# Attention block, one core: 18 of 40 probability units a head transposed in 32x32 blocks by VectorE and regrouped by DMA instead of by TensorE

**Profiler page.** How to read it: one execution, slowest core, us unless ns; L and a number is a source line. 1 busy time by engine, 2 the same in 40 slices (tenths; PEclk the granted TensorE clock), 3 DMA queues, 4 the chain that set the end, 5 groups by cost and what they waited for, 6 DMA issues and landing times. The chain is left out here.

```text
span 1221.1 us, 24102 instructions
## 1 busy us (share of the span) xinstructions
PE 1156.9 (95%) x7354; PEld 908.9 (74%) x7354; DVE 853.8 (70%) x1957; ACT 740.7 (61%) x1920; POOL 589.0 (48%) x511
## 2 busy tenths in 40 slices
PE   4859999999999999999999999999999999599997
PEld 4737777777777777777777777777777776387886
DVE  3878676767676767777776767777767685476654
ACT  2636676767676767676666666666667665254221
POOL 2446474747475657575657565665656540100000
PEclk8779999999999999999999999999999999799999
DMA  9220010101010000000000101010101010740001
GB/s 266 75 72 1 2 35 0 35 0 34 4 31 17 17 17 17 17 17 17 17 22 13 35 0 35 0 35 0 35 0 35 0 35 1 224 155 1 18 18 35
DMA packets 23163, 42.39 MB, mean 35 GB/s; under 512 B 5920, under 2 KB 15776, under 8 KB 20704
## 3 DMA queue, kind: packets, MB, share of 16 engines
q1 hardware_dynamic: 22496, 39.16, 12.0%
q0 software_dynamic: 640, 2.88, 0.9%
HBM read 31.42 MB, written 10.62 MB: 34 GB/s over the span
## 5 line engine op out<-in xcount | busy, mean ns | idle before, releaser
L991 ACT ACTIVATE prob<-scores,nm 128x512 f32<-128x512 f32 (+3 forms) x640 | 394.3, 622 | 98.1 <-DVE nm L918 84.3
L915 DVE TENSOR_REDUCE mx<-scores 128x1 f32<-128x512 f32 (+1 forms) x576 | 348.9, 619 | 72.7 <-PE scores L854 62.4
L877 PE MATMUL work<-ident,prob 128*128 128x128 f32 x2176 | 325.9, 275 | 1.0 <-ACT pt L1007 0.7
L877 PEld LDWEIGHTS work<-ident,prob 128*128 128x128 f32 x2176 | 261.2, 141 | 74.4 <-issue 32.8
L927 DVE COPY pt<-work 128x384 f32<-128x384 f32 (+2 forms) x320 | 193.7, 605 | 141.5 <-PE work L877 140.9
L852 PE MATMUL scores<-k_hi,q_hi 128*128 128x512 f32 (+3 forms) x640 | 269.2, 421 | 8.8 <-DVE q_lo L797 7.9
L865 PE MATMUL work<-pt,vals 128*64 128x256 f32 (+3 forms) x2016 | 268.8, 401 | 0.9 <-DVE pt L927 0.9
L854 PE MATMUL scores<-k_hi,q_lo 128*128 128x512 f32 (+3 forms) x640 | 232.7, 364 | 0.0
L853 PE MATMUL scores<-k_lo,q_hi 128*128 128x512 f32 (+3 forms) x640 | 231.4, 361 | 0.0
L785 POOL TENSOR_TENSOR yc<-y,cosr 64x512 f32<-64x512 f32 x60 | 76.9, 1281 | 308.3 <-ACT y L1016 308.3
L865 PEld LDWEIGHTS work<-pt,vals 128*64 128x64 f32 x2016 | 142.3, 137 | 109.1 <-issue 64.3
(11 more groups left out here) (199 smaller groups left out, 1255.5 us busy)
## 6 DMA issues: line engine op xcount, KB each, us to landing
cosr<-rl_scratch SPq DMA_DIRECT2D x16, 512.0 KB, 4.7
ot_scratch<-sinr SPq DMA_DIRECT2D x16, 512.0 KB, 4.2
ot<-ot_scratch SPq DMA_DIRECT2D x16, 512.0 KB, 10.3
xs<-in_L_attn_x_dram SPq DMA_DIRECT2D x4, 512.0 KB, 15.1
xn<-in_L_attn_W_o_dram SPq DMA_DIRECT2D x1, 2048.0 KB, 9.4
x<-in_L_attn_x_dram SPq DMA_DIRECT2D x1, 2048.0 KB, 12.4
out_dram<-res SPq DMA_DIRECT2D x4, 512.0 KB, 2.9
z<-in_L_attn_W_dq_nope_dram POOLq DMA_DIRECT2D x1, 1024.0 KB, 7.4
```

The source lines that it names most:

```text
L877: ins = pe.transpose(wbank[BANK[("t", v)]][:, k * P:(k + 1) * P], prob[:, v % SBANKS, k * P:(k + 1) * P], ident[:, :])
L915: dve.tensor_reduce(mx[:, i, k:k + 1], b, AX_X, ALU.max).then_inc(unit_max, 1)
L991: act.activation(prob[:, v % SBANKS, 0:n], sbank[v % SBANKS][:, 0:n], ACT.Exp, bias=nm[:, i:i + 1], accum_out=lsum[:, i, k:k + 1]).then_in ...
```

**Timings so far.**

| | before |
|---|---|
| time, median of 3 | 1223.04 us |
| profiled execution: time, span | 1222.91 us, 1221.1 us |
| granted TensorE clock, mean | 0.975 |
| first and last head's normalizers transposed at | 154.1 us and 1036.4 us |

**Reference program.**

```python
def rmsnorm(x, scale):
    var = jnp.mean(jnp.square(x), axis=-1, keepdims=True)
    return x * jax.lax.rsqrt(var + EPS) * scale
...
norm_q = rmsnorm(x @ W_cq, q_scale)                       # S = 2048, H = 256, QR = 128
q_nope = (norm_q @ W_dq_nope).reshape(B, S, NH, NOPE)     # 16 heads, NOPE = 128
q_rope = (norm_q @ W_dq_rope).reshape(B, S, NH, ROPE)     # ROPE = 64
norm_kv = rmsnorm(x @ W_ckv, kv_scale)                    # KVR = 64
k_nope = (norm_kv @ W_dk_nope).reshape(B, S, NH, NOPE)
value = (norm_kv @ W_dv).reshape(B, S, NH, VD)            # VD = 128
k_rope = (x @ W_krope).reshape(B, S, 1, ROPE)
...
scores = jnp.einsum('bhqd,bhkd->bhqk', query, key) * scale
scores = jnp.where(causal[None, None, :, :], scores, -1000000000.0)
attn = jax.nn.softmax(scores, axis=-1)
out = jnp.einsum('bhqk,bhkd->bhqd', attn, value)
out = out.transpose(0, 2, 1, 3).reshape(B, S, NH * VD)
return out @ W_o
...
h = _layernorm(x, axis=-1) * (1 + ca) + sa
x = x + ga * _L0_attn_ref(h, ...)
h = _layernorm(x, axis=-1) * (1 + cb) + sb
x = x + gb * _L0_ffn_ref(h, ...)                          # quantized gate, up, down; HID = 704
```

**Change tried.** A unit whose key blocks fall in the first 4 (groups 1 and 2) or 8 (groups 3 to 5) key tiles of its group is no longer sent through TensorE: VectorE transposes its 128x512 in 32x32 blocks into `blocked`, and when a set of such units is complete, 16 DMAs move the blocks between quarters of the partitions into `pt`, in pieces of 384 bytes (3 query tiles) or 256 bytes (2). There are 18 such units a head, 72 of 136 key blocks, and 80 DMAs. The other 22 units go the old way, 14 copied by ScalarE and 8 by VectorE. The value product waits for the DMAs and reads these key tiles in runs of 32 columns; key tiles go to the two halves of the array so that the columns are balanced. The lags and leads are set anew: the loop starts 9 steps in instead of 6, and each value product comes later. `zeros` becomes one column read with stride 0, and the scratch tiles share space.

```diff
 SBANKS = 5
 WBANKS = 3
 
-LEAD_S = {1: [6], 2: [7, 4], 3: [5, 6, 6], 4: [6, 6, 6, 7]}
-LEAD_M = {1: [5], 2: [6, 6], 3: [5, 6, 5], 4: [6, 6, 6, 5]}
-LEAD_E = {1: [3], 2: [4, 2], 3: [1, 3, 3], 4: [3, 4, 2, 4]}
-MAXIMA_LAST = {3: [1], 4: [1, 3]}
+LEAD_S = {1: [7], 2: [7, 3], 3: [5, 6, 6], 4: [5, 6, 6, 7]}
+LEAD_M = {1: [6], 2: [5, 5], 3: [5, 3, 5], 4: [6, 6, 6, 5]}
+LEAD_E = {1: [4], 2: [4, 2], 3: [1, 3, 3], 4: [2, 6, 1, 3]}
+MAXIMA_LAST = {3: [1], 4: [0], 1: []}
 assert NU % SBANKS == 0
 
 
 
 
-START = 6
-QP_AFTER = {9: 0, 18: 1, 25: 2, 38: 3}
+START = 9
+QP_AFTER = {12: 0, 20: 1, 29: 2, 37: 3}
 DVE_CHUNKS = 2
 GROUPS = [(0, 4), (4, 3), (7, 3), (10, 2), (12, 2), (14, 2)]
 NG = len(GROUPS)
-PV_BEFORE = {7: 0, 13: 1, 23: 2, 30: 3, 35: 4, 41: 5}
-LOW_AT = {7: 0, 13: 1, 23: 2, 30: 3, 35: 4, 41: 5}
-TAKE_AT = {7: 0, 12: 1, 23: 2, 30: 3, 35: 4, 41: 5}
+PV_BEFORE = {10: 0, 19: 1, 26: 2, 31: 3, 40: 4, 48: 5}
+LOW_AT = {10: 0, 19: 1, 26: 2, 31: 3, 40: 4, 48: 5}
+TAKE_AT = {10: 0, 19: 1, 26: 2, 33: 3, 41: 4, 48: 5}
+SETS = {1: 4, 2: 4, 3: 8, 4: 8, 5: 8}
+SLOTS = 2
+LANDING = 16 * 16
+STORE_BEHIND = 1
+ACT_MOVES = [1, 2, 4, 7, 9, 10, 11, 12, 14, 16, 17, 18, 19, 20]
 PT_COLS = [max((t + n) * n for t, n in GROUPS[b::2]) * P for b in range(2)]
 assert NG % 2 == 0
...
+def group_of_tile(i):
+
+    return next(n for n, (t, k) in enumerate(GROUPS) if t <= i < t + k)
+
+
 def blocks_of(i):
 
-    each, more = divmod(i + 1, UNITS[i])
-    return [each + (k < more) for k in range(UNITS[i])]
+    shared = SETS.get(group_of_tile(i), 0)
+    whole = shared // TPC
+    each, more = divmod(i + 1 - shared, UNITS[i] - whole)
+    return [TPC] * whole + [each + (k < more) for k in range(UNITS[i] - whole)]
...
+def by_dma(v):
+
+    return BLOCK0[v % NU] < SETS.get(group_of(v) % NG, 0)
+
+
+def first_in_set(v):
+
+    return by_dma(v) and v % NU == FIRST[GROUPS[group_of(v) % NG][0]]
+
+
+def shuffles(v):
+
+    return sum(1 for w in range(v + 1) if by_dma(w))
+
+
+def turns(v):
+
+    return sum(1 for w in range(v + 1) if not by_dma(w))
...
+SET_UNITS = {n: [v for v in range(NU) if by_dma(v) and group_of(v) == n] for n in SETS}
+SLOT = {n: k % SLOTS for k, n in enumerate(SETS)}
+SET_COLS = max(SETS[n] * GROUPS[n][1] * P for n in SETS)
+
+
+def set_before(n):
+
+    same = [m for m in SETS if SLOT[m] == SLOT[n]]
+    return same[same.index(n) - 1]
+
+
+def by_act(v):
+
+    return (turns(v) - 1) % NTURN in ACT_MOVES
...
+def halves(n):
+
+    full, tiles = GROUPS[n]
+    load, half = [0, 0], []
+    for j in range(full + tiles):
+        half.append(0 if load[0] <= load[1] else 1)
+        load[half[-1]] += tiles - max(0, j - full)
+    return half
...
-        uses.append(("t", v))
+        if not by_dma(v):
+            uses.append(("t", v))
...
+        def shuffle_slot(n):
+
+            k = GROUPS[n][1]
+            return blocked[:, SLOT[n], 0:SETS[n] * k * P].rearrange("p (j b r q) -> p j b r q", b=TPC, r=k, q=P // TPC)
+
+        def regrouped(n):
+
+            k = GROUPS[n][1]
+            return probs(n)[:, 0:SETS[n], :].rearrange("p j (b x) -> p j b x", b=TPC)
...
         def wait_moved(eng, h, v):
 
-            eng.wait_ge((even_moved, odd_moved)[v % 2], after(h, NU // 2, v // 2 + 1))
+            act = by_act(v)
+            eng.wait_ge(act_moved if act else dve_moved, after(h, moves(NU - 1, act), moves(v, act)))
 
         def low_from(c):
 
@@ -855,15 +935,21 @@
 
             def values(h, n, at_end=False):
 
-                last = group_units(n)[1]
+                full, tiles = GROUPS[n]
                 bank_free(h, ("o", n), at_end)
-                wait_moved(pe, h, last - 1)
-                wait_moved(pe, h, last)
-                full, tiles = GROUPS[n]
-                for j in range(full + tiles):
+                for act in (True, False):
+                    wait_moved(pe, h, group_moves(n, act)[-1])
+                if n in SETS:
+                    pe.wait_ge(landed[n], after(h, LANDING, LANDING))
+                half = halves(n)
+                first, stop = [half.index(a) for a in range(2)], [full + tiles - 1 - half[::-1].index(a) for a in range(2)]
+                for j, a in enumerate(half):
                     q0 = max(0, j - full) * P
-                    ins = pe.matmul(outputs(n)[j % 2 * KVR:(j % 2 + 1) * KVR, q0:tiles * P], vals[:, j, :],
-                                    probs(n)[:, j, q0:tiles * P], start=(j < 2), stop=(j >= full + tiles - 2))
+                    src = probs(n)[:, j, q0:tiles * P]
+                    if j < SETS.get(n, 0):
+                        src = src.rearrange("p (b r q) -> p r b q", b=TPC, r=tiles)
+                    ins = pe.matmul(outputs(n)[a * KVR:(a + 1) * KVR, q0:tiles * P], vals[:, j, :], src,
+                                    start=(j in first), stop=(j in stop))
                 ins.then_inc(pv_done, 1)
 
             def step(h, v, last=False):
@@ -871,12 +957,13 @@
                     values(h, PV_BEFORE[v], last)
                 if last and v >= NU:
                     return
-                pe.wait_ge(exp_done, after(h, NU, v + 1))
-                bank_free(h, ("t", v), last)
-                for k in range(width(v) // P):
-                    ins = pe.transpose(wbank[BANK[("t", v)]][:, k * P:(k + 1) * P],
-                                       prob[:, v % SBANKS, k * P:(k + 1) * P], ident[:, :])
-                ins.then_inc(turned, 1)
+                if not by_dma(v):
+                    pe.wait_ge(exp_done, after(h, NU, v + 1))
+                    bank_free(h, ("t", v), last)
+                    for k in range(width(v) // P):
+                        ins = pe.transpose(wbank[BANK[("t", v)]][:, k * P:(k + 1) * P],
+                                           prob[:, v % SBANKS, k * P:(k + 1) * P], ident[:, :])
+                    ins.then_inc(turned, 1)
                 for n in ahead(LEAD_S, v, last):
...
-            def move_odd(h, v):
-                if v % 2 == 0:
-                    return
-                dve.wait_ge(turned, after(h, NU, v + 1))
-                if first_in_group(v):
-                    dve.wait_ge(pv_done, after(h, NG, group_of(v) + 1))
-                dve.tensor_copy(transposed(v), turned_bank(v)).then_inc(odd_moved, 1)
+            def move(h, v):
+                if by_dma(v):
+                    n, n_h = group_of(v) % NG, v // NU
+                    if first_in_set(v) and set_before(n) < n:
+                        dve.wait_ge(landed[set_before(n)], after(h, LANDING, LANDING * (n_h + 1)))
+                    elif first_in_set(v) and n_h:
+                        dve.wait_ge(landed[set_before(n)], after(h, LANDING, LANDING * n_h))
+                    dve.wait_ge(exp_done, after(h, NU, v + 1))
+                    j0, i = BLOCK0[v % NU], TILE_OF[v % NU]
+                    dve.transpose(shuffle_slot(n)[:, j0:j0 + TPC, :, i - GROUPS[n][0], :].rearrange("p j b q -> p (j b) q"),
+                                  prob[:, v % SBANKS, :].rearrange("p (b q) -> p b q", q=P // TPC)).then_inc(shuffled, 1)
+                elif not by_act(v):
+                    dve.wait_ge(turned, after(h, NTURN, turns(v)))
+                    if first_move(v):
+                        dve.wait_ge(pv_done, after(h, NG, group_of(v) + 1))
+                    dve.tensor_copy(transposed(v), turned_bank(v)).then_inc(dve_moved, 1)
 
             def take_outputs(h, n):
                 dve.wait_ge(on_ready, after(h, NC, chunk_behind(n) + 1))
@@ -933,7 +1029,7 @@
                 if q0:
                     dve.tensor_copy(to[:, 0:q0], outputs(n)[0:KVR, 0:q0])
                 cols = slice(q0, GROUPS[n][1] * P)
-                dve.tensor_tensor(to[:, cols], outputs(n)[0:KVR, cols], tmp[:, cols], ALU.add).then_inc(o_taken, 1)
+                dve.tensor_tensor(to[:, cols], outputs(n)[KVR:P, cols], tmp[:, cols], ALU.add).then_inc(o_taken, 1)
...
+                if v >= SBANKS:
+                    if by_dma(v - SBANKS):
+                        act.wait_ge(shuffled, after(h, NDMA, shuffles(v - SBANKS)))
+                    else:
+                        act.wait_ge(turned, after(h, NTURN, turns(v - SBANKS)))
                 if k == 0:
...
-                act.activation(tmp[:, cols], outputs(n)[KVR:P, cols], ACT.Copy).then_inc(tmp_ready, 1)
-
-            def move_even(h, v):
-                if v % 2:
+                act.activation(tmp[:, cols], outputs(n)[0:KVR, cols], ACT.Copy).then_inc(tmp_ready, 1)
+
+            def move(h, v):
+                if by_dma(v) or not by_act(v):
                     return
-                act.wait_ge(turned, after(h, NU, v + 1))
-                if first_in_group(v):
+                act.wait_ge(turned, after(h, NTURN, turns(v)))
+                if first_move(v):
                     act.wait_ge(pv_done, after(h, NG, group_of(v) + 1))
-                act.activation(transposed(v), turned_bank(v), ACT.Copy).then_inc(even_moved, 1)
...
-            with sp.Fori(0, NH) as h:
```

(94 more changed lines are left out.)

**Predicted.** TensorE was taken to bound the attention loop at 58.8 us a head, falling to 53.5 with waits. 16 heads times 5.3 us saved 85 and a longer fill and drain cost 5: 1223 - 85 + 5 = 1143 us, range 1100 to 1205.

**Effect.** Change in run time: +8.7%.

The changed kernel takes 1329.8 us (median of 4, 1328.41 to 1331.9) against 1223.36 in the same job: slower, ratio 1.0873 (95% interval 1.0854 to 1.0892). The prediction was 1143 us, faster.

A forecast was written before the change was run, and what follows sets the result against it.

The forecast's parts named there:

- TensorE would be relieved by 6 to 7 us a head, to a floor of 52.2 us: Attention loop: 72 of a head's 136 block transposes leave TensorE, saving 6.0 to 7.2 us a head, floor about 52.2.
- VectorE's transpose of 128x512 would take 0.71 us, and VectorE 48.1 us a head: VectorE per head: drops 12 copies (7.3 us), gains 18 transposes (12.8 us), reaching 48.1 us, 92% of TensorE's new floor.
- a slope of 1.05 ns a column: VectorE's copies: about 1.05 ns a column, used to scale the 128x32 transpose's 0.213 us to 0.71 us for 128x512.
- A small piece would cost 20 to 25 ns in a DMA engine: Regrouping in the DMA engines: 16,384 pieces of 256 or 384 B take 20 to 26 us a head, which fits.
- the case named as the strongest way to be slower: Regrouping DMAs: pieces at about 60 ns take 61 us a head, giving about 1265 us; all slower cases together 0.18.
- "At 0.418 us an issue that is 33 us of the queue ... It fits": Issuing queue: the regrouping's 80 DMAs a head take 33 us to issue, which fits with little slack.
- the 53.5 forecast: Attention loop: a head's forecast time in us, TensorE's floor of about 52.2 plus 1.3 for waits.
- "6.7 us for each set against 9 to 11 steps": Regrouping: issuing a set takes 6.7 us, while its value product comes 9 to 11 steps of 1.3 us later.
- "I add 1.3 us a head": Attention loop: 1.3 us a head added because VectorE, at 92% of the floor, no longer absorbs waits for free.
- the 6.5% forecast: Whole kernel: the predicted gain, from 1223 us to 1143 us.
- A longer fill and drain would cost 5 us beside 16 heads: Outside the loop: 9 steps of lag instead of 6 and the last set's landing give back 5 of 85 us saved.

**Why the prediction was wrong.**

**The main cause.** SyncE's queue issues the new DMAs one after another, 80 a head, and this takes 54.4 us, 0.68 each (0.645 from start to start within a set). The same queue spends 5.1 us a head on the normalizers and the output store. These 59.5 us are longer than the 56.9 us a head that everything else in the changed kernel needs; with 5.6 us in which the queue waits for transposes they make the head of 65.1. With the same bytes in the same pieces but 20, 40 or 60 issues a head, the blocks left in their own partitions, the kernel took 1194.8, 1194.75 and 1199.3 us; with 80 it took 1329.9, as the change did. With 40 and 40 idle ones, which move only 15.5 KB each, it took 1271.4. With 80 issues but a third fewer packets and VectorE transposes it took 1305.6.

**TensorE would be relieved by 6 to 7 us a head, to a floor of 52.2 us: right, at the low end.** With 20 issues a head TensorE is busy 52.7 us a head (185.03 of 200 us at full clock, 56.9 us a head), against 58.6 before, 5.9 us less. Reading the moved tiles in runs of 32 columns cost nothing in the product: from 500 to 700 us those of 256 columns took 383 ns there and 382 before.

**VectorE's transpose of 128x512 would take 0.71 us, and VectorE 48.1 us a head: right.** It took 0.700 us, and VectorE 47.8 us a head with 20 issues. The forecast used a slope of 1.05 ns a column; its two copies, 687 and 549 ns, give 1.08 and 0.73 us, which changes little.
**A small piece would cost 20 to 25 ns in a DMA engine, so the engines would keep up: right, a little on the high side.** The queue's packets took 36.8% of 16 engines over 1327.5 us against 12.0% over 1221.1; the difference, 5470 us over 282,624 packets, is 19 ns each. Therefore the case named as the strongest way to be slower, pieces at 60 ns and 1265 us, didn't come true either: the kernel is slower, but for another reason.

**"At 0.418 us an issue that is 33 us of the queue ... It fits": here the prediction failed**, in the size of a term and in the comparison. The 0.418 us was read from DMAs of 2 KB in 16 rows of 128 bytes. The new ones, 48 or 64 KB in 128 or 256 pieces, take 0.610 us and 0.645 from start to start, and with one of 1.6 us a head and the steps between the sets 54.4 us, not 33. And the queue's other work was left out of the sum: 4.2 us a head in which it issues the normalizers' small stores, waits for them and issues the broadcast, and 0.9 for the output store. Together they are 59.5 us a head, above both the 53.5 forecast and the 58.8 before. Eighty times 0.645 us alone, 51.6, would still have passed for a fit under 53.5; it takes the rest of the queue's program to see the bound. A queue that issues and waits in order is an engine with a busy time of its own; it was not put beside the others.

**"6.7 us for each set against 9 to 11 steps": the size was off, the effect was second.** A set takes 10.3 us to issue. With 12 DMAs a set and 8.0 us the head stayed at 56.9 us. With 80 issues a head it matters for 3.7 us: the head takes 65.1 when all 16 must land, 61.4 when the first 8 suffice. Part of it is that five sets share two slots, so that a head's first set must wait for the last one of the head before to land, 3.0 us in one head; a third slot wasn't tried.

**"I add 1.3 us a head" for waits: too small.** With 20 issues a head the head took 56.9 us, 4.2 above TensorE's busy time, with TensorE waiting for exponentials. So with cheap issue the change would have been worth 2.3% (ratio 0.9772), not the 6.5% forecast. Whether the lags, VectorE's order of work or its higher load makes these waits wasn't tried, nor was a way to move blocks between the partition quarters in fewer issues.

**A longer fill and drain would cost 5 us beside 16 heads: the number held by luck.** Counted so, 16 heads times 6.27 us are 100 of the 106 us, and 6 are left. Outside the 15 periods the span has 338.8 us before, 351.2 after, and 337.6 with 4 DMAs a set, so the extra comes with the issues and not with the longer lags that the forecast named.

In sum: 15 periods times 8.15 us (65.08 - 56.93) is 122 us; with 13.6 us outside them they make the 136 us of span that the issues cost. Without those the change stands 28 us below the old kernel, with them 106 above.

The Trainium skill (DMA: Bandwidth & Descriptors, "Issuing engines are not separate DMA queues") says that issuing from several engines at once saves only the sequencer's time to initiate a DMA, which is usually small beside the DMA. Here it wasn't small: it was 0.645 us beside 2.1 us to landing, and it bound the kernel. Whether a second issuing queue would help, no run here shows.

**What to carry to other kernels.**

Put each DMA-issuing queue into the table of engines: the number of its issues times their start-to-start time, read from DMAs of a like shape, plus every wait that stands in its program, and compare that with the period of the loop. When work is moved off a full engine to DMAs, count the issues before the bytes: halving them from 80 to 40 a head was worth 135 us here, while removing a third of the packets and of VectorE's transposes was worth 24, with more work for TensorE. To tell a rate from a latency, add idle work behind the work in question.

**What the runs showed of the hardware.**

The time of an issue hardly followed size: 0.42 us for 2 KB in 16 rows and 0.50 and 0.55 for the broadcast and the output store of 512 KB, but about 0.65 from start to start for 16 KB in 128 pieces of 124 bytes, for 48 KB in 128 pieces and for 64 KB in 256, and a median duration of 0.668 for 192 or 256 KB in 512 or 1,024 pieces, which landed after 2.4 and 4.0 us. In each of the changed kernel's 15 periods the second issue behind the output store took 1.6 us, and so it did where the regrouping was left out; with 8 or 12 issues a set only one issue of the loop took over 1.3. Why isn't known. GpSimd's addition of a column read with stride 0 took 1,039 ns where the addition of a full tile took 1,277 (both 128x512).
